# A six-layer transformer block on eight cores: gamma on the normalised data, one product fewer in the quantised network, and low-part products last

## The edit

The integer weights of the quantised network, shifted by 128, are used as one operand `w1` without a low part. Gamma is a per-partition scale in the copy that makes `uh` and in the subtraction that makes `ul`. The preparation steps of the two parts go. In `ffn`, two products per chunk remain; the low-part product waits for `split_ready`, the high-part product only for `uh_ready`. Everywhere else `mm3` becomes `of_weights` or `of_data`, with the same three products in another order, the one with the data's low part last; in the query product, the causal `kv` products and the last stage's gate and up products that one has its own wait. The router and the first expert stage keep their wait ahead of all products.

```diff
-        w1h, w1l = sb("w1h", [P, F], F32R), sb("w1l", [P, F], F32R)
+        w1 = sb("w1", [P, F], F32R)
@@ ScalarE
-                act.activation(uh[:, cols], src[:, 0:cols.stop - cols.start], ACT.Copy).then_inc(uh_ready, 1)
+                if p in FFNS:
+                    act.activation(uh[:, cols], src, ACT.Identity, scale=small[:, S_GA:S_GA + 1]).then_inc(uh_ready, 1)
+                else:
+                    act.activation(uh[:, cols], src[:, 0:cols.stop - cols.start], ACT.Copy).then_inc(uh_ready, 1)
...
-            act.wait_ge(w1_ready, 1)
-            act.activation(w1h[:, :], w1g, ACT.Copy).then_inc(w1_hi, 1)
@@ VectorE
-                dve.tensor_tensor(ul[:, cols], bank_of(("ln", L))[:, 0:cols.stop - cols.start],
-                                  uh[:, cols].bitcast(F32), ALU.subtract).then_inc(split_ready, 1)
+                if L // 2 in FFNS:
+                    dve.scalar_tensor_tensor(out=ul[:, cols], in0=src, scalar=small[:, S_GA:S_GA + 1],
+                                             in1=uh[:, cols].bitcast(F32), op0=ALU.mult, op1=ALU.subtract)\
+                        .then_inc(split_ready, 1)
+                else:
+                    dve.tensor_tensor(ul[:, cols], src, uh[:, cols].bitcast(F32), ALU.subtract).then_inc(split_ready, 1)
...
             dve.wait_ge(q_loaded, 16)
+            dve.tensor_scalar(w1[:, :], raw_q[:, 0, :], -128.0, None, ALU.add).then_inc(w1_ready, 1)
+            norm(0)
             dve.wait_ge(small_loaded, 16)
-            dve.tensor_scalar(w1g, raw_q[:, 0, :], -128.0, small[:, S_GA:S_GA + 1], ALU.add, ALU.mult)\
-                .then_inc(w1_ready, 1)
-
-            dve.tensor_scalar(w1f, raw_q[:, 0, :], -128.0, None, ALU.add).then_inc(beta_ready, 1)
-            norm(0)
-            dve.wait_ge(w1_hi, 1)
-            dve.tensor_tensor(w1l[:, :], w1g, w1h[:, :].bitcast(F32), ALU.subtract).then_inc(w2_ready, 1)
@@ TensorE
-            def mm3(dst, ah, al, bh, bl, start=True, stop=True):
-                pe.matmul(dst, ah, bl, start=start, stop=False)
-                pe.matmul(dst, al, bh, start=False, stop=False)
-                return pe.matmul(dst, ah, bh, start=False, stop=stop)
+            def of_weights(dst, wh, wl, dh, dl, *low):
+
+                pe.matmul(dst, wh, dh, start=True, stop=False)
+                pe.matmul(dst, wl, dh, start=False, stop=False)
+                for what in low:
+                    pe.wait_ge(*what)
+                return pe.matmul(dst, wh, dl, start=False, stop=True)
+
+            def of_data(dst, dh, dl, wh, wl, *low):
+
+                pe.matmul(dst, dh, wh, start=True, stop=False)
+                pe.matmul(dst, dh, wl, start=False, stop=False)
+                for what in low:
+                    pe.wait_ge(*what)
+                return pe.matmul(dst, dl, wh, start=False, stop=True)
@@ TensorE, ffn
                         if k == 0:
+                            pe.wait_ge(uh_ready, 2 * p + c + 1)
+                        f = slice(k * P, (k + 1) * P)
+                        dst = take(1 + m % 4, (h_ready, m + 1))
+                        pe.matmul(dst, w1[:, f], uh[:, tok(c)], start=True, stop=False)
+                        if k == 0:
                             pe.wait_ge(split_ready, 2 * p + c + 1)
-                        f = slice(k * P, (k + 1) * P)
-                        mm3(take(1 + m % 4, (h_ready, m + 1)), w1h[:, f], w1l[:, f], uh[:, tok(c)], ul[:, tok(c)]).then_inc(y_full, 1)
+                        pe.matmul(dst, w1[:, f], ul[:, tok(c)], start=False, stop=True).then_inc(y_full, 1)
@@ TensorE, query product; the causal kv and the last stage's gate and up products likewise
-                pe.wait_ge(split_ready, 2 * LIN + c + 1)
-                mm3(take(1 + c, (eq_ready, c + 1)), wh[:, W_Q:W_Q + P], wl[:, W_Q:W_Q + P], uh[:, tok(c)], ul[:, tok(c)])\
-                    .then_inc(q_full, 1)
+                pe.wait_ge(uh_ready, 2 * LIN + c + 1)
+                of_weights(take(1 + c, (eq_ready, c + 1)), wh[:, W_Q:W_Q + P], wl[:, W_Q:W_Q + P], uh[:, tok(c)],
+                           ul[:, tok(c)], (split_ready, 2 * LIN + c + 1)).then_inc(q_full, 1)
```

More of the change, by code:

```diff
@@ L273, in macaron @@
         raw_q = pool1[:, o:o + 2 * F].bitcast(I32).rearrange("p (a n) -> p a n", a=2); o += 2 * F
-        w1g = pool1[:, o:o + F]; o += F
         assert o <= max(SU * CW, 5 * S + TB)
@@ L285, in macaron @@
         yt = [hflat[:, S + 2 * D * t:S + 2 * D * (t + 1)].rearrange("p (t d) -> p t d", t=2) for t in range(4)]
-        w1f = hflat[:, 0:F]
         uf = sb("uf", [P, TB, P + 2])
@@ L327, in macaron @@
         rows_clear, wp_loaded = sem("rows_clear"), sem("wp_loaded")
-        w1_ready, w1_hi, w2_ready, prep, hi_ready = (
-            sem("w1_ready"), sem("w1_hi"), sem("w2_ready"), sem("prep"), sem("hi_ready"))
+        w1_ready, w2_ready, prep, hi_ready = sem("w1_ready"), sem("w2_ready"), sem("prep"), sem("hi_ready")
         stats_ready, rstd_ready, norm_ready, tap_ready = (
@@ L334, in macaron @@
         uh_ready, uf_ready, split_ready = sem("uh_ready"), sem("uf_ready"), sem("split_ready")
-        beta_ready, b1_full, b1_ready = sem("beta_ready"), sem("b1_full"), sem("b1_ready")
+        b1_full, b1_ready = sem("b1_full"), sem("b1_ready")
         x_ready, acc_ready = sem("x_ready"), sem("acc_ready")
@@ L606, in _ @@
             pool.wait_ge(prep, 2)
-            pool.wait_ge(w2_ready, 2)
+            pool.wait_ge(w2_ready, 1)
             pool.memset(vx[:, :, D:D + 1], 1.0).then_inc(ones_ready, 1)
@@ L712, in linear @@
                 act.wait_ge(prep, 2)
-                act.wait_ge(w2_ready, 2)
+                act.wait_ge(w2_ready, 1)
                 q_features(0)
@@ L853, in split @@
                 cols = cols_of(L)
+                src = bank_of(("ln", L))[:, 0:cols.stop - cols.start]
                 dve.wait_ge(uh_ready, L + 1)
-                dve.tensor_tensor(ul[:, cols], bank_of(("ln", L))[:, 0:cols.stop - cols.start],
-                                  uh[:, cols].bitcast(F32), ALU.subtract).then_inc(split_ready, 1)
+                if L // 2 in FFNS:
[4 more added lines that the diff above has]
+                    dve.tensor_tensor(ul[:, cols], src, uh[:, cols].bitcast(F32), ALU.subtract).then_inc(split_ready, 1)
             def update(L, scale):
@@ L1181, in ffn @@
                             bias(0)
-                            pe.wait_ge(w2_ready, 2)
+                            pe.wait_ge(w2_ready, 1)
                         pe.wait_ge(h_ready, m + 1)
@@ L1197, in kv_product @@
                     i = 2 * t + e
-                    ins = mm3(dst[:, e * 256:(e + 1) * 256], uh[:, i * P:(i + 1) * P],
-                              ul[:, i * P:(i + 1) * P], wh[:, W_KV:W_KV + 2 * P], wl[:, W_KV:W_KV + 2 * P])
+                    ins = of_data(dst[:, e * 256:(e + 1) * 256], uh[:, i * P:(i + 1) * P],
+                                  ul[:, i * P:(i + 1) * P], wh[:, W_KV:W_KV + 2 * P], wl[:, W_KV:W_KV + 2 * P])
                 ins.then_inc(kv_full, 1)
@@ L1275, in route @@
                     cols = slice(c0 + t * P, c0 + (t + 1) * P)
-                    ins = mm3(T[:, t * 32:t * 32 + NR + 1], uh[:, cols], ul[:, cols], wh[:, W_R:W_END], wl[:, W_R:W_END])
+                    ins = of_data(T[:, t * 32:t * 32 + NR + 1], uh[:, cols], ul[:, cols], wh[:, W_R:W_END], wl[:, W_R:W_END])
                 ins.then_inc(lg_full, 1)
@@ L1289, in gate_up @@
                 gate, up = (take(b, (su_ready, m + 1)) for b in gates(m))
-                mm3(gate[:, 0:w], gh[:, f], gl[:, f], uh[:, cols], ul[:, cols]).then_inc(gate_full, 1)
-                mm3(up[:, 0:w], vh[:, f], vl[:, f], uh[:, cols], ul[:, cols]).then_inc(up_full, 1)
+                of_weights(gate[:, 0:w], gh[:, f], gl[:, f], uh[:, cols], ul[:, cols]).then_inc(gate_full, 1)
+                of_weights(up[:, 0:w], vh[:, f], vl[:, f], uh[:, cols], ul[:, cols]).then_inc(up_full, 1)
             def down(m):
@@ L1310, in moe1_step @@
                     high, low, done = (gh, gl, gate_full) if s[0] == "gate" else (vh, vl, up_full)
-                    pe.wait_ge(split_ready, 2 * MOE1 + c + 1)
+                    pe.wait_ge(uh_ready, 2 * MOE1 + c + 1)
                     cols = slice(c * P, (c + 1) * P)
                     dst = take(BANK_OF[s], (su_ready, m + 1))
-                    mm3(dst[:, 0:w], uh[:, cols], ul[:, cols], high[:, f], low[:, f]).then_inc(done, 1)
+                    of_data(dst[:, 0:w], uh[:, cols], ul[:, cols], high[:, f], low[:, f],
+                            (split_ready, 2 * MOE1 + c + 1)).then_inc(done, 1)
                 if s[0] == "turn":
@@ L1354, in step @@
                     w0 = 0 if i in OWN else D
-                    pe.wait_ge(split_ready, 2 * CAUSAL + i // CT + 1)
+                    pe.wait_ge(uh_ready, 2 * CAUSAL + i // CT + 1)
                     T = take(BANK_OF[s], (v_ready, i + 1))
-                    mm3(T[:, w0:3 * D], uh[:, i * P:(i + 1) * P], ul[:, i * P:(i + 1) * P],
```

(13 more changed lines are left out.)

## What the kernel has to compute

```python
def layernorm(x): return (x - mean(x)) / sqrt(var(x) + 1e-5)

def ffn(x):                                  # quantised: hidden size 128 -> 512 -> 128
    h = layernorm(x) * ln_gamma + ln_beta
    w1 = (fc1_q - 128) * fc1_scales          # fc1_q: integers; one scale per output column
    w2 = (fc2_q - 128) * fc2_scales
    return x + 0.5 * (silu(h @ w1 + fc1_bias) @ w2 + fc2_bias)

x = x + 0.5 * ffn(layernorm(x))              # stage FFN0
x = x + linear_attention(layernorm(x))       # stage LIN
x = x + 0.5 * ffn(layernorm(x))              # stage FFN1
x = x + 0.5 * moe(layernorm(x))              # stage MOE0: 16 experts, top 2, and a shared one
x = x + causal_attention(layernorm(x))       # stage CAUSAL
x = x + 0.5 * moe(layernorm(x))              # stage MOE1
# x: 2 x 1024 x 128, float32
```

## Where the time went without the edit

| | before |
|---|---|
| median of 3 timed runs | 241.26 us |
| all runs | 241.26, 250.13, 241.25 us |
| span in the profile, slowest core (3) | 235.6 us |
| spans of all cores | 232.0 to 235.6 us |
| TensorE busy | 210.7 us (89%) |
| VectorE busy | 135.3 us (57%) |
| ScalarE busy | 108.5 us (46%) |
| GpSimd busy | 71.9 us (31%) |
| chain that ended last: TensorE / VectorE / issue / GpSimd / ScalarE | 49% / 16% / 4% / 3% / 1% |

### One profiled run, no edit

How to read it: one execution, slowest core, us unless ns; L and a number is a source line. 1 busy time by engine, 2 the same in 40 slices (tenths; PEclk the granted TensorE clock), 3 DMA queues, 4 the chain that set the end, 5 groups by cost and what they waited for, 6 DMA issues and landing times.

```text
span 235.6 us, 4244 instructions; the slowest of 8 cores (232.0 to 235.6 us)
## 1 busy us (share of the span) xinstructions
PE 210.7 (89%) x1483; PEld 146.7 (62%) x1483; DVE 135.3 (57%) x420; ACT 108.5 (46%) x207; POOL 71.9 (31%) x111
## 2 busy tenths in 40 slices
PE   7798789899998899999998988489999999998686
PEld 2577676654787686799687866236544444445575
DVE  0663754887435966123769779943676775132670
ACT  2179656601852335111144513507756456876241
POOL 3677420605842200894942420520000000100500
PEclk9679999999999999999999999859999999999999
DMA  4791000000000007939900000000000000000000
GB/s 108 220 271 43 3 1 1 4 0 0 0 3 0 1 25 205 216 64 210 186 3 0 4 0 0 0 3 1 3 0 0 3 3 0 3 1 3 0 0 24
DMA packets 4686, 9.49 MB, mean 40 GB/s; under 512 B 533, under 2 KB 1047, under 8 KB 4666
## 3 DMA queue, kind: packets, MB, share of 16 engines
q1 hardware_dynamic: 4516, 9.21, 16.1%
q10 hardware_dynamic: 150, 0.01, 0.1%
HBM read 9.02 MB, written 0.20 MB: 39 GB/s over the span
## 4 chain that ended last, share of the span: by engine, by line
PE 49%; DVE 16%; issue 4%; POOL 3%; ACT 1%; POOLq 0%; DVEq 0%; ACTq 0%
PE bank L1344 6%; PE bank L1396 6%; PE bank L1301 5%; PE bank L1386 5%; PE bank L1138 4%; PE bank L1140 4%; PE bank L1139 4%; PE bank L1134 3%; PE bank L1185 3%; DVE mx L1048 2%; PE bank L1329 2%; PE bank L1379 2%; DVE hn L847 2%; DVE rot L453 2%; DVE rot L448 1%
## 5 line engine op out<-in xcount | busy, mean ns | idle before, releaser
L1048 DVE TENSOR_REDUCE mx<-bank 128x1 f32<-128x512 f32 x48 | 31.0, 686 | 16.1 <-PE bank L1388 10.3
L771 ACT ACTIVATE pool<-bank 128x512 f32<-128x512 f32 x48 | 28.4, 597 | 15.2 <-PE bank L1396 11.0
L387 POOL TENSOR_TENSOR hbuf<-pool,gb 128x512 f32<-128x512 f32 x19 | 23.9, 1282 | 31.6 <-DMA gb<-cw_rows 16.0
L526 POOL TENSOR_SCALAR rtmp<-mv 128x4 f32<-128x4 f32 (+1 forms) x12 | 4.3, 360 | 83.6 <-DVE mv L837 83.3
L1134 PE MATMUL bank<-still 128*128 128x512 bf16 x95 | 27.2, 440 | 2.9 <-DVE mx L1048 1.8
L1025 DVE TENSOR_TENSOR pool<-sg,bank 128x512 f32<-128x512 f32 (+1 forms) x26 | 17.0, 662 | 17.3 <-PE bank L1140 16.4
L744 ACT ACTIVATE sg<-bank 128x512 f32<-128x512 f32 (+1 forms) x26 | 14.8, 579 | 24.3 <-PE bank L1140 24.0
L1396 PE MATMUL bank<-qz,kt 128*128 128x512 f32 x48 | 22.7, 475 | 0.0
L1301 PEld LDWEIGHTS bank<-dw,hbuf 128*128 128x128 f32 x160 | 19.7, 191 | 2.2 <-POOL hbuf L387 0.9
L847 DVE TENSOR_SCALAR hn<-x,mv,rs 128x128 f32<-128x128 f32 x42 | 14.5, 406 | 10.8 <-POOL rs L527 6.3
L1301 PE MATMUL bank<-dw,hbuf 128*128 128x128 f32 x160 | 20.5, 277 | 0.1
(11 more groups left out here) (200 smaller groups left out, 428.9 us busy)
## 6 DMA issues: line engine op xcount, KB each, us to landing
gb<-cw_rows SPq DMA_DIRECT2D x8, 512.0 KB, 8.6
gb<-cw_rows SPq DMA_DIRECT2D x4, 256.0 KB, 10.9
pool<-gw_in SPq DMA_DIRECT2D x1, 640.0 KB, 6.3
pool<-uw_in SPq DMA_DIRECT2D x1, 640.0 KB, 8.5
dw<-dw_in SPq DMA_DIRECT2D x1, 640.0 KB, 9.9
x<-x_in SPq DMA_DIRECT2D x2, 256.0 KB, 5.3
pool<-q_in SPq DMA_DIRECT2D x2, 256.0 KB, 5.6
pool<-wa_in SPq DMA_DIRECT2D x1, 393.0 KB, 3.8
```

The source lines that it names most:

```text
L387: eng.tensor_tensor(hbuf[:, m % HB, :], su[:, m % SU, :], gb[:, m % GB, :], ALU.mult)\
L771: act.activation(pb[:, n % PB, :], bank_of(s), ACT.Exp, scale=SCALE).then_inc(p_ready, 1)
L1048: dve.tensor_reduce(mx[:, t, g * GH + h, half:half + 1], bank_of(s), AX.X, ALU.max).then_inc(a_free, 1)
```

## A guess before measuring

TensorE was taken to bound the two feed-forward stages. Removed products 2.8 us plus earlier starts 1.6 us minus unshrunk weight preparation 0.5 us gave 3.9 us, so 241.3 us becomes 237.4 us, range 235.5 to 239.4 us.

## On the chip

The edit saved 2.5% of the run time.

| | before | after |
|---|---|---|
| time, median of the executions in the comparison | 241.26 us | 235.17 us |
| ratio after to before | | 0.9754, 95% interval 0.9709 to 0.98 |
| profiled execution: time, span of the slowest core | -, 235.6 us | 235.84, 234.1 us |
| spans of all cores in it | 232.0 to 235.6 us | 229.7 to 234.1 us |
| TensorE / VectorE / ScalarE / GpSimd busy | 210.7 / 135.3 / 108.5 / 71.9 us | 210.9 / 134.4 / 108.1 / 71.6 us |

What follows compares the result with a forecast made beforehand.

Steps and rivals of the forecast that it cites:

- the time would fall by 3.9 us to 237.4 us: Whole kernel: 241.3 us falls to 237.4 us; chance 0.22 of over 2% faster, 0.74 within 2%, 0.04 over 2% slower.
- six of eight removed products count in each feed-forward stage: Both feed-forward stages: two removed products become idle time before the transposes; six at 0.23 us save 1.4 us per stage.
- The deduction of 0.5 us for this preparation: First feed-forward stage: ScalarE's and VectorE's preparation of expert weights will not shrink, so 0.5 us is taken back.
- the products with the high part start earlier and bring 1.6 us: Products start at uh, not 0.6 us later at ul: 0.5 and 0.2 us feed-forward, 0.7 linear, 0.2 last stages.
- the new scale costs nothing: Copy making uh and split making ul: the scale adds no instruction, so no time was counted for it.
- the weight preparation stood beside a wait: The removed high part, low part and second shift stood beside a wait for the statistics, so no gain was counted.
- a longer gap before the transposes of the third half: Gap of 1.28 us grows about half a microsecond, clock falls to 0.50; about 241 us, or 247 with a second fall.

## Review

### Why the prediction was right in direction, and which terms were off

The main cause of the measured outcome: work left the path, 2.0 us of it at full clock (76.62 to 74.61 us in the six stretches that changed). The third product and the weight preparation removed with the old order kept brought 1.0 us of it, and the new order on top of them 1.0 us. Where the clock was at half near 11 us, as on most traced cores, the first stage's first half gave 0.9 us and not 0.2 (7.22 to 6.29 us), through the product. What the first comparison shows beyond that, 241.26 to 235.17 us, is the granted clock. Before, the median core took 237.2 us when its mean clock was 0.957 and 232.7 us at 0.978, and a time is that of the slowest of eight cores. In a later comparison the unchanged kernel had 238.70 us, and the changed one with its old weight preparation put back, whose stages are the same, 235.84 us. With the idle stretches near the end filled in both, so that the clock no longer fell there, they differ by 2.4 us.

**That the time would fall by 3.9 us to 237.4 us, range 235.5 to 239.4.** The measured 235.5 us (median of all four executions) is on the lower edge, and the ratio of 0.9754 is a fall of 2.5%, which was given a chance of 0.22. Against the steadier 238.7 us of before the fall is 2.9 to 3.5 us. That this is near the forecast of 3.9 us is in good part luck: the sum was one of work alone, and the work that left the path is half of it, 2.0 us at full clock. The rest goes with the granted clock, at the start and in the last stage, which the forecast had only as a risk of the changed kernel.

**That six of eight removed products count in each feed-forward stage, 2.8 us together.** This is the step that failed. With the product and preparation removed and the old order kept, the second feed-forward stage shrank by 0.8 us (15.82 to 15.04), not 1.4, and the first one by 0.2 us in its first half (6.31 to 6.10) and nothing in its second (11.39 to 11.37). A third product put back into the changed kernel lengthened the second stage by 0.69 us and the first one, at full clock, by nothing. The forecast looked only at the products ahead of the update of x. The first three also stand ahead of the transposes of the second half, which need the normalised data. In the second stage these transposes had no wait before and wait 0.35 us with the products alone removed, 0.58 us in the full change: of 0.69 us of removed products 0.17 us counted up to there. In the first half of the first stage it is the same, there they wait 0.52 us. In the second half of that stage VectorE prepares the low part of the gate weights, in order, ahead of the update of x, and this begins only when ScalarE has made the high part. Moving it behind the update let the update come 0.5 us earlier; the stage then grew by 0.6 us, since GpSimd's small operations of the statistics took 1.38 and 2.12 us beside VectorE's two subtractions. The deduction of 0.5 us for this preparation was the right idea, at less than half its size: of the 1.4 us of the first stage 0.2 us came at full clock, so 1.2 us were missing, part of them through the wait of the transposes.

**That the products with the high part start earlier and bring 1.6 us.** Right, a little high: the new order alone took 0.64 us out of the linear stage (0.7 forecast), 0.1 us each out of the first stage's second half and the second feed-forward stage (0.7 forecast for both stages), and the last stage went from 15.07 to 14.71 us (0.2 forecast), together 1.2 us. The first stage's first half is not among them, since with this order alone no traced core was at full clock there. In time the order brought nothing that could be measured by itself: ratio 1.0004 (0.995 to 1.0058), with 49 of 64 cores at a mean clock under 0.967, against 44 of 112 before.

**That the new scale costs nothing, as it adds no instruction.** A small miss: the copy takes 0.69 us and not 0.60, the subtraction 0.75 us and not 0.69. The first stage's second half is 0.1 us longer for it.

**That the weight preparation stood beside a wait.** Right. Put back into the changed kernel it cost nothing on cores of like clock (229.6 and 229.7 us).

**That a longer gap before the transposes of the third half might let the clock fall there.** The gap grew by 0.2 us, from 1.28 to 1.50 us, and not by the half microsecond feared, and the clock stayed at full speed on all eight traced cores. The risk was real at this place all the same: with the update of x moved forward in the first stage the gap was 2.59 us, the clock fell behind it on five of eight cores, and the stretch took 7.6 and not 6.97 us. It was also real near the end. There TensorE idles 1.61, 0.52 and 0.37 us within 4 us in the changed kernel, and 1.61, 0.51 and 0.69 us before. Where the clock fell there, the changed kernel's last stretch took 16.8 to 17.0 us and not 14.7 us. Filling these stretches with constant products took the fall away and made the kernel before 0.7% faster (ratio 0.9932, 0.9889 to 0.9976), the changed one no faster.

Not settled: why the fall near the end is frequent in some kernels and rare in others. The kernel with one more product than the changed one has the same last stage and its full-clock stages differ by 0.7 us in all, yet it took 238.88 us against 235.17 us; 38 of 56 of its cores were under 0.967, and 5 of 24 of the changed one's (6 of 32 with the preparation put back). The Trainium skill, page "TensorE: Matmul & The Clock Gate", section "What's actually happening", says that the gate watches activity on a schedule of its own that a kernel's start does not reset, so one kernel shows different numbers of slow products from run to run. The traces agree as far as they go: cores of one execution with the same program have mean clocks from 0.956 to 0.985. That a shift of a stage by some tenths moves it into or out of reach of such a schedule would fit; no run here shows it.

### What to carry to other kernels

A product removed from a stage counts only between two points where the engine itself is what the others wait for: mark every transpose and update inside the stage, and ask at each what will be ready first once the engine is faster. When a kernel runs on eight cores and its time is that of the slowest, compare stretches core by core where the granted clock is the same; the timed medians of kernels that differ by 0.7 us of work here differed by 3.0 to 3.7 us. Constant products in the idle stretches of the last stage were worth 0.7% in the kernel whose clock fell there often and nothing in the one where it fell rarely, so count the falls before filling.

### What the runs showed of the hardware

Near the end the clock fell where no idle stretch was longer than 1.61 us, on some cores and not on others in the same execution, and such a fall cost 2.0 to 2.3 us in the last stage. Behind an idle stretch of 2.59 us it fell on five of eight cores, at a cost of 0.7 us there; behind one of 1.50 us at the same place on none of eight. GpSimd's operation on 128x4 elements took 0.24 us by itself and 1.38 us beside a VectorE subtraction with both inputs in SBUF, and the one behind it 1.03 us by itself and 2.12 us beside one. The Trainium skill, page "GPSIMD Engine Reference", section "1. Specifications", says that GpSimd shares its SBUF interfaces with VectorE and names instructions with two SBUF inputs as ones that contend; these rows agree.
